# Squared attention in fills of four banks: one key tile against the queries of two or four heads

### What does this kernel compute?

```python
qh = q.reshape(B, S, H, hd).transpose(0, 2, 1, 3)
kh = k.reshape(B, S, H, hd).transpose(0, 2, 1, 3)
vh = v.reshape(B, S, H, hd).transpose(0, 2, 1, 3)
scores = jnp.einsum('bhnd,bhmd->bhnm', qh, kh) / jnp.sqrt(jnp.float32(hd))
causal = jnp.tril(jnp.ones((S, S), dtype=bool))
scores = jnp.where(causal[None, None], scores * scores, 0.0)
self_attn = jnp.einsum('bhnm,bhmd->bhnd', jax.nn.silu(scores), vh)
```

### What does the change do?

A fill is now four banks. Each group has three: kind 0 is key tile 0 of all four images against the 256 queries of heads 0 and 1, kind 1 the same for heads 2 and 3, and kind 2 is key tile 1 against the last 128 queries of all four heads. A fill has 4 score matmuls of 512 columns, and 8 (kinds 0, 1) or 16 (kind 2) value matmuls, two fills behind. It is used in two halves of two banks each, which go round in six banks. The mask is multiplied by half: 512 columns in kinds 0 and 1, 1024 in kind 2. ScalarE squares 512 columns for each half of kinds 0 and 1, and nothing in kind 2. VectorE squares the diagonals of one half in kinds 0 and 2 (512 and 1024 columns) and copies the group before out in kind 1; GpSimd squares the rest. A Silu has 2048 columns. ScalarE's order is both Squares of a fill, then the Silu of the fill before.

```diff
--- before.py
+++ after.py
@@ -1414,18 +1414,42 @@
     pv_copied = sem("sa_pv_copied")
     added_up = sem("sa_added_up")
 
-    order = [(g, h, jp) for g in range(G) for h in range(AH) for jp in range(2)]
-    NU = len(order)
-    UG = NU // G
-    SLOTS = 8
-    LAG = 6
+    KINDS = 3
+    NF = G * KINDS
+    SLOTS = 3
+    LAG = 2
     SUMMED = NCH - 1
+    HP = AH // 2
 
     def rows_of(j):
         return slice(32 * j, 32 * j + 32)
 
-    def diagonal(u):
-        return m.att[:, u % SLOTS, :, :].rearrange("p k (d n) -> p k d n", n=128)[:, :, 0::2, :]
+    def up_to(t, counts):
+
+        g, kind = divmod(t, KINDS)
+        return g * counts[-1] + counts[kind]
+
+    SQUARES_BY_DVE = (1, 1, 2)
+    SQUARES_BY_POOL = (1, 3, 4)
+    BELOW = (2, 4, 4)
+
+    def half_banks(t, a):
+        slot = (2 * t + a) % 3
+        return ps[:, 2 * slot:2 * slot + 2, :]
+
+    def half_att(t, a):
+        return m.att[:, t % SLOTS, 2 * a * CH:2 * (a + 1) * CH]
+
+    def diagonals(t, a):
+
+        if t % KINDS == KINDS - 1:
+            return half_att(t, a).rearrange("p (q n) -> p q n", n=128)
+        return half_att(t, a).rearrange("p (q n) -> p q n", n=N)[:, :, 0:128]
+
+    def diagonal_scores(t, a):
+        if t % KINDS == KINDS - 1:
+            return half_banks(t, a).rearrange("p b (h n) -> p (b h) n", n=128)
+        return half_banks(t, a).rearrange("p b (h n) -> p (b h) n", n=N)[:, :, 0:128]
 
     norm = m.after_experts
 
@@ -1450,25 +1474,31 @@
                 if t % 4 == 3:
                     mm.then_inc(v_ready, 1)
 
-            def scores(u0):
-
-                g, h, _ = order[u0]
-                if u0 % (2 * UG) == 0:
+            def scores(t):
+
+                g, kind = divmod(t, KINDS)
+                if t % (2 * KINDS) == 0:
                     pe.wait_ge(q_masked, AH * (g // 2 + 1))
-                if u0 == 2:
+                if t == 1:
                     pe.wait_ge(v_biased, 2)
-                if u0 >= 2:
-                    pe.wait_ge(causal_done, u0 - 1)
-                    pe.wait_ge(below_squared, u0 - 1)
-                for s in range(S):
-                    at = g * N + s * 128
-                    for u in (u0, u0 + 1):
-                        for k in range(2):
-                            rows = rows_of(2 * order[u][2] + k)
-                            mm = pe.matmul(ps[:, 2 * (u % 3) + k, s * N:N + s * 128], k_[rows, at:at + 128],
-                                           m.qm[rows, h, at:(g + 1) * N], start=True, stop=True)
-                        if s == S - 1:
-                            mm.then_inc(scores_ready, 1)
+                if t:
+                    pe.wait_ge(causal_done, 2 * t - 1)
+                    before = up_to(t - 2, BELOW) if t > 1 else 0
+                    if kind:
+                        pe.wait_ge(below_squared, before + 1)
+                    else:
+                        pe.wait_ge(below_squared, before)
+                for j in range(J):
+                    o = half_banks(t, j // 2)[:, j % 2, :]
+                    if kind == KINDS - 1:
+                        mm = pe.matmul(o, k_[rows_of(j), g * N + 128:(g + 1) * N],
+                                       m.qm[rows_of(j), :, g * N + 128:(g + 1) * N], start=True, stop=True)
+                    else:
+                        mm = pe.matmul(o, k_[rows_of(j), g * N:g * N + 128],
+                                       m.qm[rows_of(j), HP * kind:HP * (kind + 1), g * N:(g + 1) * N],
+                                       start=True, stop=True)
+                    if j % 2:
+                        mm.then_inc(scores_ready, 1)
 
             def position(g, s):
                 if s == 0:
@@ -1478,39 +1508,38 @@
                 pe.matmul(ps[:, 6 + g % 2, N:2 * N], vtok[:, (2 * g + s) * 128:(2 * g + s + 1) * 128],
                           m.relt[:, s, :], start=(s == 0), stop=(s == S - 1))
 
-            def values(u0):
-
-                g, h, _ = order[u0]
-                if u0 % UG == 0:
+            def values(t):
+
+                g, kind = divmod(t, KINDS)
+                if kind == 0:
                     if g == 0:
                         pe.wait_ge(v_biased, NCH)
                         for s in range(S):
                             position(0, s)
                     pe.wait_ge(v_spread, AH if g < 2 else 2 * AH)
-                pe.wait_ge(act_done, u0 // 2 + 1)
-                for s in range(S):
-                    at = 0 if s == 0 else N
-                    for k in range(2):
-                        for u in (u0, u0 + 1):
-                            j = 2 * order[u][2] + k
-                            mm = pe.matmul(ps[rows_of(j), 6 + g % 2, s * 128:N], vm[:, (2 * g + s) * J + j, h, :],
-                                           m.att[:, u % SLOTS, k, at:at + N - s * 128],
-                                           start=(h == 0 and s == 0), stop=(h == AH - 1 and s == S - 1))
-                            if k == 1 and s == S - 1:
-                                mm.then_inc(pv_ready, 1)
-                if g + 1 < G and u0 % UG >= UG - 2 * S:
-                    position(g + 1, u0 % UG // 2 - S)
-
-            for u in range(0, NU + LAG, 2):
-                if u < NU:
-                    scores(u)
-                if u < LAG:
+                pe.wait_ge(act_done, t + 1)
+                s = kind // 2
+                width = N - 128 * s
+                for i in range(CH // width):
+                    h = i if s else HP * kind + i
+                    for j in range(J):
+                        mm = pe.matmul(ps[rows_of(j), 6 + g % 2, s * 128:N], vm[:, (2 * g + s) * J + j, h, :],
+                                       m.att[:, t % SLOTS, j * CH + i * width:j * CH + (i + 1) * width],
+                                       start=(h == 0 and s == 0), stop=(h == AH - 1 and s == S - 1))
+                mm.then_inc(pv_ready, 1)
+                if g + 1 < G and kind:
+                    position(g + 1, kind - 1)
+
+            for t in range(NF + LAG):
+                if t < NF:
+                    scores(t)
+                if t < LAG:
                     pe.wait_ge(v_biased, NCH)
-                    keep_busy(pe, m, 7, 1)
-                if u >= LAG:
-                    values(u - LAG)
-                if u >= NU + LAG - 4:
-                    keep_busy(pe, m, 2 * ((NU - 3) % 3), 1)
+                    keep_busy(pe, m, 7, 2)
+                if t >= LAG:
+                    values(t - LAG)
+                if t >= NF + LAG - 2:
+                    keep_busy(pe, m, 0, 1)
 
         @block.vector
         def _(dve):
@@ -1528,7 +1557,7 @@
                 dve.tensor_scalar(m.qm[:, h, c], q[:, c], m.hcol[:, h:h + 1], None, ALU.mult).then_inc(q_masked, 1)
 
             def copy_out(g):
-                dve.wait_ge(pv_ready, UG * (g + 1))
+                dve.wait_ge(pv_ready, KINDS * (g + 1))
                 dve.tensor_copy(m.sapa[:, :, g * N:(g + 1) * N],
                                 ps[:, 6 + g % 2, :].rearrange("p (i n) -> p i n", i=2)).then_inc(pv_copied, 1)
 
@@ -1540,22 +1569,20 @@
                 dve.tensor_tensor(vtok[:, k * CH:(k + 1) * CH].rearrange("p (a d) -> p a d", d=32),
                                   ps[:, NCH + k, :].rearrange("p (a d) -> p a d", d=32),
                                   m.bv[:, None, :].broadcast_to([128, 16, 32]), ALU.add).then_inc(v_biased, 1)
-            for u in range(NU):
-                dve.wait_ge(scores_ready, u + 1)
-                if u >= SLOTS:
-                    dve.wait_ge(pv_ready, u - SLOTS + 1)
-
-                dve.tensor_tensor(diagonal(u),
-                                  ps[:, 2 * (u % 3):2 * (u % 3) + 2, :]
-                                  .rearrange("p k (d n) -> p k d n", n=128)[:, :, 0:3:2, :],
-                                  m.causal[:, None, None, :].broadcast_to([128, 2, 2, 128]),
-                                  ALU.mult).then_inc(causal_done, 1)
-                if u % 2:
-                    dve.wait_ge(causal_done, u)
-                    dve.tensor_tensor(diagonal(u - 1), diagonal(u - 1), diagonal(u - 1),
+            for t in range(NF):
+                if t >= SLOTS:
+                    dve.wait_ge(pv_ready, t - SLOTS + 1)
+                for a in range(2):
+                    dve.wait_ge(scores_ready, 2 * t + a + 1)
+                    dve.tensor_tensor(diagonals(t, a), diagonal_scores(t, a),
+                                      m.causal[:, None, :].broadcast_to(list(diagonals(t, a).shape)),
+                                      ALU.mult).then_inc(causal_done, 1)
+                if t % KINDS != 1:
+                    dve.wait_ge(causal_done, 2 * t + 2)
+                    dve.tensor_tensor(diagonals(t, 1), diagonals(t, 1), diagonals(t, 1),
                                       ALU.mult).then_inc(diag_squared[0], 1)
-                if u % UG == UG - 1 and u > UG:
-                    copy_out(u // UG - 1)
+                elif t > KINDS:
```

(53 more changed lines are left out.)

### Where does the old version spend its time?

How to read it: one execution, slowest core, us unless ns; L and a number is a source line. 1 busy time by engine, 2 the same in 40 slices (tenths; PEclk the granted TensorE clock), 3 DMA queues, 4 the chain that set the end, 5 groups by cost and what they waited for, 6 DMA issues and landing times. The chain is left out here.

```text
span 569.2 us, 15183 instructions
## 1 busy us (share of the span) xinstructions
PE 501.3 (88%) x6304; PEld 294.4 (52%) x6311; DVE 409.4 (72%) x751; ACT 312.2 (55%) x543; POOL 162.8 (29%) x216
## 2 busy tenths in 40 slices
PE   8857778999989798989898888989999999899993
PEld 3447654466756463346555544445663655266520
DVE  5768978686354589968788868967766786667663
ACT  3256635242443211256988877355766576667582
POOL 0116423000000000042576750000781286038500
PEclk9987799999999879999999999979999999999997
DMA  8410007000000066000000000000000000000002
GB/s 262 43 11 3 2 3 243 1 2 1 1 2 2 0 149 149 0 2 1 3 1 2 2 2 21 2 12 8 2 2 12 2 2 1 13 1 2 1 7 77
DMA packets 22559, 15.02 MB, mean 26 GB/s; under 512 B 17465, under 2 KB 20569, under 8 KB 22362
## 3 DMA queue, kind: packets, MB, share of 16 engines
q1 hardware_dynamic: 22490, 14.00, 9.8%
HBM read 8.71 MB, written 1.08 MB: 17 GB/s over the span
## 5 line engine op out<-in xcount | busy, mean ns | idle before, releaser
L2339 DVE TENSOR_REDUCE R<-ps 128x4 f32<-128x1024 f32 x48 | 56.6, 1221 | 22.7 <-PE ps L1861 22.4
L2245 POOL TENSOR_TENSOR R<-R 128x512 f32<-128x512 f32 x42 | 53.5, 1273 | 16.2 <-ACT R L2162 16.2
L2162 ACT ACTIVATE R<-ps 128x512 f32<-128x512 f32 x96 | 52.0, 597 | 11.0 <-PE ps L1873 10.9
L1615 POOL TENSOR_TENSOR R<-R 128x512 f32<-128x512 f32 x32 | 45.4, 1418 | 35.7 <-DVE R L1548 35.7
L1548 DVE TENSOR_TENSOR R<-ps,lasting 128x512 f32<-128x512 f32 x64 | 41.2, 685 | 11.7 <-PE ps L1468 11.7
L1873 PE MATMUL ps<-tmpA,R 32*128 32x256 f32 x384 | 48.3, 378 | 0.0
L1582 ACT ACTIVATE R<-R 128x1536 f32<-128x1536 f32 x32 | 47.3, 1479 | 0.1
L1861 PE MATMUL ps<-R,tmpA 32*128 32x256 f32 x384 | 45.4, 392 | 0.0
L1468 PE MATMUL ps<-R,Q 32*128 32x128 f32 (+1 forms) x512 | 29.9, 346 | 10.0 <-ACT R L1598 10.0
L1873 PEld LDWEIGHTS ps<-tmpA,R 32*128 32x128 f32 x384 | 36.5, 185 | 0.5
L1468 PEld LDWEIGHTS ps<-R,Q 32*128 32x128 f32 x512 | 23.9, 184 | 20.8 <-DVE R L1548 16.9
(11 more groups left out here) (337 smaller groups left out, 1106.5 us busy)
## 6 DMA issues: line engine op xcount, KB each, us to landing
R<-z SPq DMA_DIRECT2D x32, 128.0 KB, 2.4
R<-in_qv SPq DMA_DIRECT2D x1, 2560.0 KB
x<-in_x SPq DMA_DIRECT2D x4, 256.0 KB, 3.7
out<-x SPq DMA_DIRECT2D x4, 256.0 KB, 3.2
lasting<-in_lasting SPq DMA_DIRECT2D x1, 811.0 KB, 8.3
early<-in_early SPq DMA_DIRECT2D x1, 793.5 KB, 6.9
scatter<-in_scatter SPq DMA_DIRECT2D x1, 512.0 KB, 5.4
P<-scratch_w SPq DMA_DIRECT2D x16, 32.0 KB, 2.6
```

The costliest lines, as they stand in the source:

```text
L1615: pool.tensor_tensor(diagonal(u), diagonal(u), diagonal(u), ALU.mult).then_inc(diag_squared[1], 1)
L2162: act.activation(m.et[:, g % 2, j, :], ps[:, turned_bank(g, j), :], ACT.Exp)\
L2245: pool.tensor_tensor(m.esum[:, g % 2, two, :], m.et[:, g % 2, two, 0:N], m.et[:, g % 2, two, N:2 * N], ALU.add).then_inc(sg["halves_added" ...
L2339: dve.tensor_reduce(m.parts[:, g % 2, :, a:a + 2, 3 * g].rearrange("p s i -> p i s"), ps[:, a:a + 2, :].rearrange("p i (s m) -> p i s m", ...
```

### What were the times without the change?

| what | us |
|---|---|
| median of 3 executions (lowest, highest) | 569.37 (567.63, 572.46) |
| the profiled execution: its time, its span | 570.99, 569.2 |
| the stage, first score matmul to the end of the last copy out of PSUM | 260.8 to 340.9 |
| 290 to 310 us: PE, VectorE, ScalarE, GpSimd busy | 17.5, 17.8, 17.9, 14.1 of 20.0 |
| granted TensorE clock from 250 to 340 us, and over the span | 1.00, 0.959 |

### Did it help?

The kernel now needs 3.6% more time.

The changed kernel takes 589.57 us (median of 4 executions, 587.79 to 597.38), the kernel before 568.50 us (4 executions, 566.95 to 572.46): a ratio of 1.0356, with a 95% interval from 1.0317 to 1.0395. It is slower by 3 to 4%. The profiled execution took 590.6 us with a span of 588.8 us, beside 570.99 and 569.2 before.

The account below looks back on a forecast made before the run. The prediction took a loop through the Silu of kind 2 as the bound: 9.1 us a group against 9.2, start and end differing by under 1 us. Almost all the saving turns into waits, so 569 us, range 562.5 to 576.

Parts of the forecast that it names:

- the loop that sets the time: In the stage, from one Silu of kind 2 to the next: 9.1 us a group, against 9.2 before the change.
- ScalarE is full now, at 9.0 us a group, and would need 8.1; VectorE would need 7.8: Busy time inside the stage: ScalarE the fullest engine, 9.0 to 8.1 us a group; VectorE about 8.9 to 7.8.
- Scores and values fall to far fewer matmuls: On TensorE in the stage: far fewer than 16 matmuls for a pair, so its throughput isn't the limit.
- The loop and its order: Silu of kind 2, values, position, next kind 2's scores, VectorE's masks and square, two Squares, next Silu of kind 2.
- The loop is 9.1 us: Values, position and scores 1.7 us, VectorE 4.3, two Squares 1.2, Silu of kind 2 1.9: 9.1 a group.
- the Squares: In the loop on ScalarE: two Squares of 512 columns, 1.2 us.
- Scores 0.7: In the loop on TensorE: scores of the next kind 2 take 0.7 us.
- Values 0.7 to 0.9: In the loop on TensorE: the 16 values after the Silu of kind 2 take 0.7 to 0.9 us.
- Position, about 0.2 left for it: In the loop on TensorE: a position matmul between values and scores, not priced alone; the three total 1.7 us.
- VectorE's square of 1024 columns 1.22: In the loop on VectorE: a pass of 1024 columns at about 1.22 us, within VectorE's 4.3 us.
- Start and end differ by under 1 us: Start and end, outside the loop, change by under 1 us.
- The slow side: TensorE busy some 60% instead of 87%, clock falls, loop's values and scores double: 1 us a group, 577 us; over 1% slower 0.22.

Follow-up runs that it names:

- the kernel with both repairs: Changed kernel with four slots, values three fills behind, and VectorE squaring the first half of kinds 0 and 2, GpSimd the second: 577.62 us, ratio 1.0168.

### Why was the prediction wrong?

The prediction was no change, 569 us within 562.5 to 576; the kernel takes 589.57 us, 3.6% more by the ratio. The prediction found the loop that sets the time; it missed the loop's size, and one wait inside it altogether.

**The main cause.** A group (four images) is now three fills, kinds 0, 1 and 2, where kind 2 holds the second key tile of all four heads. In the changed kernel one chain of waits closes through all engines once a group, and takes 10.84 us, where a group of the kernel before took 9.18 us. The chain is: mask of kind 0, its two Squares, the Silu of kind 2, the values of kind 2, a position matmul, the scores of the next kind 2, two masks, VectorE's square. Seven groups are 11.1 us of the 16.45 us by which the stage grew, 1.6 of them from one group at the lower clock. The strongest proof is a ScalarE Copy of 1024 columns added to each group: ahead of the Silu of kind 1 it left the group at 10.84 us and the kernel took 582.57 us; ahead of the Silu of kind 2 it made the group 12.9 to 13.4 us and the kernel took 600.49 us. With the values taken out of that chain (four slots, three fills behind) and VectorE's square started ahead of GpSimd's, a group took 9.09 us and the kernel 577.62 us. What is left over the kernel before lies behind the loop, in the stage's end and in the code that follows it.

Step by step:

- *ScalarE is full now, at 9.0 us a group, and would need 8.1; VectorE would need 7.8.* ScalarE was not full: the 9.0 us are a sum of overlapping records, and it was busy 8.1 of 9.18 us a group. Its new pieces were right: the Silu of 2048 columns took 1.91 us for 1.9 forecast, the Square of 512 took 0.60. Its saving did go into waits, as said: its idle time ahead of the Squares is 24.6 us where it was 10.1. VectorE's pieces add up to 8.8 us and not 7.8, as its two squares cost 1.89 and 1.03 us instead of 1.22 and 0.68.
- *Scores and values fall to far fewer matmuls.* Only the scores did, from 512 records to 192; the values have 512 records in both kernels. TensorE was forecast to be busy some 60% of the stage; it was busy 75% of a group, with the same 8.1 us as before.
- *The loop and its order.* Right: each link that the prediction named is in the timeline, in that order.
- *The loop is 9.1 us.* This is the step that failed; it is 10.84 us. Four terms were too small, together by 1.8 us, and the Squares 0.1 us too large.
  - Scores 0.7, measured 1.25. The prediction gives no working for the 0.7, which is about the duration of one matmul record of 512 columns (0.59 to 0.69 us). The starts in the trace show that all four matmuls, one to each group of 32 rows, run their first pass side by side and 0.53 us later their second, so both halves are ready only at the end, and the mask starts 1.17 to 1.25 us behind their start.
  - Values 0.7 to 0.9, measured 1.01: 16 matmuls leave 32 records, and the 0.86 us of the kernel before are of 16 records.
  - Position, about 0.2 left for it, measured 0.63. Moved behind the values of other kinds, it gave a group of 10.21 us.
  - VectorE's square of 1024 columns 1.22, measured 1.81 from its start to the next mask (1.89 long). This was not a size but a wait that the prediction did not have. With VectorE squaring the first half, and so starting ahead of GpSimd, it took 1.22 us, and a group 10.17. In the kernel before VectorE's square followed its mask at once and GpSimd's began 0.16 us after it; in the changed kernel GpSimd gets a half that is ready one mask earlier, and VectorE stands behind it. The Trainium skill has this in "SBUF — State Buffer", section "Who interferes with whom": a VectorE instruction with two SBUF inputs contends with a GpSimd instruction that reads SBUF, for a port pair that one of them locks, and "Issue order, not op shape, decides who blocks." The trace agrees: the same square took 1.89 us behind GpSimd's and 1.22 ahead of it, and in the first case it ended 1.09 us after GpSimd's had.
- *Start and end differ by under 1 us.* The start did, by 0.2 us. The end took 17.77 us for 12.64, 5.1 more. In the kernel with the Copy ahead of the Silu of kind 1, whose last group ran at full clock, it took 14.60 us. By that, 3.2 us go with the clock and 2.0 us are left, which is put down to the bigger passes that nothing overlaps any more (a square behind GpSimd's, a Silu of 1.91 us, 32 records of values); this split was not tested by itself.
- *The slow side: the clock falls in the loop and costs 1 us a group.* The mechanism is there but was the smaller part: one group of 12.43 us (1.6 us) and 3.2 us in the last one, 4.8 us in all. The price forecast for it was somewhat low where it struck: 1.6 us in one group, and 1.0 to 1.5 us a group when the added Copy made TensorE wait 2.11 us in each.

So of the 16.45 us, the loop at full clock and the bigger passes at the ends account for about 11.7, the granted clock for about 4.8. The spans differ by another 3.1 us that lie before and behind the stage, in code that is the same. The kernels run here began this stage anywhere from 256.6 to 263.5 us, the later the lower the clock granted before it (0.95 down to 0.91). In the kernel with both repairs, 5.4 of the 6.6 us by which its span exceeds the kernel before's arise behind the stage, with the clock at 0.79 and 0.83 in the first 20 us there, against 1.00. What sets the clock in those places is left open, and so is why it falls in one group and not in the next, which waits as long.

### What carries over to other kernels?

Fewer and longer instructions take busy time off one engine (ScalarE 8.1 to 7.6 us a group here), which gains nothing where no engine was full; they also shrink the number of pieces in flight, and a loop that was hidden by distance (values six units behind in eight slots) surfaces when the distance is two fills in three slots. Before such a change add up the one loop that returns to its own Silu or buffer, with the time from the start of a group of matmuls to the consumer's start as the trace shows it, not one matmul's duration, and count records, not calls. Where VectorE and GpSimd both read two SBUF operands, let the one on the loop start first.

### What did the runs show of the hardware?

- A VectorE product of two SBUF operands behind a GpSimd product took 1.89 us for 1024 columns and 1.03 for 512; ahead of it 1.22 and, in the kernel before, 0.68. GpSimd's product of 512 columns took 1.04 us ahead of VectorE's and 1.42 behind it; of 1024 columns 1.89 and 2.8.
- Four float32 matmuls of 512 columns on four groups of 32 rows take 1.14 us together at full clock, in two passes side by side, and hand over together. Where the clock was at its lower level for most of them (0.57 granted from 313 to 315 us) they took 1.72 us.
- With 1.05 us more to wait in each group TensorE ran part of six of seven groups at 1.2 GHz (0.70 granted from 294 to 298 us) in the slowest of six executions, and each lost 1.0 to 1.5 us on top of the wait itself; with the same 1.07 us of ScalarE work placed where nobody waits for it, no group changed.
- The start of the same stage behind the same code moved from 256.6 to 263.5 us while the clock granted in the first 250 us went from 0.95 to 0.91, over eight traces of one program with eight forms of this stage.
